# Taps stored by strips, V reloaded by block rows, expert outputs scattered into token order, four routing slots

### What does this kernel compute?

```python
x = x + conv(_ln_c(x), ...)       # deformable 3x3 convolution, 8 images, 256 channels, 64x64
t = _to_tokens(x)                 # 32768 tokens of 256
t = t + ffn(_ln_t(t), ...)        # 8 experts, top 1, capacity 5120 tokens each
x = _from_tokens(t, x)
...
# ffn
idx = jnp.argmax(probs, axis=-1)
pos = (jnp.cumsum(one_hot, axis=0) * one_hot).sum(-1).astype(jnp.int32) - 1
buf = jnp.zeros((E, C, D)).at[idx, pos_safe].set(x, mode='drop')
hmid = jax.nn.relu(jnp.einsum('ecd,edf->ecf', buf, w1) + b1[:, None, :])
ybuf = jnp.einsum('ecf,efd->ecd', hmid, w2) + b2[:, None, :]
y_tok = ybuf[idx, pos_g] * (prb * kept)[:, None]
```

### What does the change do?

Tap weights are stored so that those of one strip lie together, and a strip's taps are loaded by four transfers, one for each group, where one was used. Each block row of V has its own semaphore and is reloaded when its own matmuls have ended. A row of `xe` grows from 256 to 272 floats and carries the number of its token; the experts scatter result rows by that number into the same array in token order, and `combine` loads them as plain blocks. Route has four slots where it had two.

```diff
@@ conv_features
-                        sp.dma_start(taps_t[n, h, :, :, N * c:N * (c + 1)], KB[:, c % 2, :, h]).then_inc(ks_st[c % 2], 16)
+                        for base, size, at, k in strip_pieces(c):
+                            dst = taps_t[n, h, P * PARTS * base:P * PARTS * (base + size)].rearrange(
+                                "(p r w) -> p r w", r=PARTS, w=size)[:, :, N * c + at - base:N * c + at - base + k]
+                            sp.dma_start(dst, KB[:, c % 2, :, h, at:at + k]).then_inc(ks_st[c % 2], 16)
@@ deform
             def image(n, last):
                 for s in range(NS):
                     if s + 2 < NS or not last:
-                        sp.wait_ge(d_mm, n * ROWS + rows_through(KC * s + KC - 1))
-                        sp.sem_inc(passed, 1)
-                        load_values(n + (s + 2) // NS, (s + 2) % NS)
+                        for i in range(len(strips[(s + 2) % NS])):
+                            sp.wait_ge(d_mm, n * ROWS + row_at(s, KC - 1, min(i, len(strips[s]) - 1)) + 1)
+                            sp.sem_inc(passed, 1)
+                            load_values(n + (s + 2) // NS, (s + 2) % NS, i)
...
-                act.dma_start(KT[:, u % 2].rearrange("p g y w -> p g (y w)")[:, :, :size],
-                              parts[n, h, :TR, :, c0:c0 + size]).then_inc(kt_in[u % 2], 16)
+                rows = taps_t[n, h, P * PARTS * c0:P * PARTS * (c0 + size)].rearrange("(g q w) -> g q w", g=GH, w=size)
+                for g in range(GH):
+                    act.dma_start(KT[:, u % 2, g].rearrange("p y w -> p (y w)")[:, :size], rows[g, :TR]) \
+                        .then_inc(kt_in[u % 2], 16)
...
-                if h == 0 and i == 0:
-                    pe.wait_ge(v_in[s % 2], n * V_IMG[s % 2] + 16 * NBX * sum(len(strips[k]) for k in range(s % 2, s + 1, 2)))
+                if h == 0:
+                    pe.wait_ge(v_in[s % 2][i], n * values_in(s % 2, i, NS) + values_in(s % 2, i, s + 1))
@@ route
-        XT = sb("XT", [P, 2, NT, C])
+        XT = sb("XT", [P, SLOTS, NT, ROWW])
...
-                    act.wait_ge(sc_st[c % 2], n * (16 * NT * NCH // 2) + 16 * NT * (c // 2))
+                    act.wait_ge(sc_st[c % SLOTS], scattered(n, c))
...
-                V.tensor_copy(OHALL[:, tiles], OH[:, :NT])
...
+                V.tensor_copy(XT[:, c % SLOTS, :, C], own[:, tiles])
...
-            last(V.tensor_tensor(OHALL[:], OHALL[:], over(first, NTOK), ALU.mult))
-            last(V.tensor_reduce(own[:], OHALL[:], AX.X, ALU.add))
-            last(V.scalar_tensor_tensor(own[:], own[:], float(TM), PALL[:], ALU.mult, ALU.add))
-            last(V.tensor_tensor(yrow[:], own[:], PALL[:], ALU.mult))
@@ experts
-                pool.dma_start(ye[bass.ds(j * TM, TM), :].rearrange("(t p) c -> p t c", p=P), Y[:, s]) \
-                    .then_inc(y_st[s], 16)
+                for t in range(NT):
+                    pool.indirect_dma_start(
+                        out=xe, out_offset=bass.IndirectOffsetOnAxis(ap=ID[:, s, t:t + 1], axis=0),
+                        in_=Y[:, s, t], in_offset=None).then_inc(y_st[s], 16)
...
+                nc.vector.tensor_scalar(EMPTY[:], XR[:, s, :, C], 0.5, None, ALU.is_lt).then_inc(empty, 1)
+                nc.vector.tensor_tensor(EMPTY[:], EMPTY[:], trash[:, s], ALU.mult).then_inc(empty, 1)
+                nc.vector.tensor_tensor(ID[:, s], EMPTY[:], XR[:, s, :, C], ALU.add).then_inc(id_done, 1)
@@ combine
+        rows = y.rearrange("(n c t p) w -> n c p t w", n=B, c=NCH, p=P)[:, :, :, :, :C]
...
+                    sp.wait_ge(t_mm, n * NCH + max(c - 3, 0))
+                    sp.dma_start(YG[:, c % 4], rows[n, c]).then_inc(g_in[c % 4], 16)
...
-                    for t in range(NT):
-                        pool.indirect_dma_start(
-                            out=YG[:, c % 4, t], out_offset=None, in_=ye,
-                            in_offset=bass.IndirectOffsetOnAxis(ap=IDX[:, c % 4, t:t + 1], axis=0)) \
-                            .then_inc(g_in[c % 4], 16)
```

More of the change, by code:

```diff
@@ L33 @@
 PARTS = 3
+STRIP = 3
+ROWW = 272
 def conv_features(nc, x, dw_w, dw_b, om_w, om_b, vp_w, vp_b, ident_d, mean_d, turn_d,
@@ L52, in conv_features @@
     NBY, WP = v_blk.shape[1], v_blk.shape[2]
-    ZB = 2048
+    ZB, EDGE = 9 * ROWW, 2048
     LR = HW // C // NCH
+    SPAN = STRIP * BH * W
     XM = W // (C // H)
@@ L159, in stores, with strip_pieces, tap_stores @@
             return n * (each * NCH // 2) + each * (c // 2)
+        def strip_pieces(c):
+            parts = []
+            for base in range(0, HW, SPAN):
+                size = min(SPAN, HW - base)
+                lo, hi = max(N * c, base), min(N * (c + 1), base + size)
+                if lo < hi:
+                    parts.append((base, size, lo - N * c, hi - lo))
+            return parts
+        def tap_stores(n, c):
+            before = [16 * KC * len(strip_pieces(k)) for k in range(c % 2, NCH, 2)]
+            return n * sum(before) + sum(before[:c // 2])
         def value_rows(c):
@@ L210, in _ @@
                 sp.wait_ge(v_st[k], value_stores(B, k))
-                sp.wait_ge(ks_st[k], 8 * KC * B * NCH)
+                sp.wait_ge(ks_st[k], tap_stores(B, k))
                 sp.wait_ge(om_st[k], 8 * B * NCH)
@@ L225, in _ @@
             last.then_inc(prep, 1)
-            fills = routed_x.shape[0] * C // (B * P * ZB)
-            assert fills * B * P * ZB == routed_x.shape[0] * C and 3 + fills <= NCH
+            fills = routed_x.shape[0] * ROWW // (B * P * ZB)
+            assert fills * B * P * ZB == routed_x.shape[0] * ROWW and 3 + fills <= NCH
             xz = routed_x.rearrange("(b f q) c -> b f (q c)", b=B, f=fills).rearrange(
@@ L250, in fill @@
                     between = vflat[n, side - ends:side - ends + (NBY - 1) * side].rearrange(
-                        "(b z) -> b z", z=side)[:, :2 * ends].rearrange("b (k z) -> b k z", z=ZB)
-                    pads = [(between, zero[:NBY - 1].unsqueeze(1).broadcast_to([NBY - 1, 2 * ends // ZB, ZB]))]
+                        "(b z) -> b z", z=side)[:, :2 * ends].rearrange("b (k z) -> b k z", z=EDGE)
+                    pads = [(between, zero[:NBY - 1, :EDGE].unsqueeze(1).broadcast_to([NBY - 1, 2 * ends // EDGE, EDGE]))]
                 elif c < 3 + fills:
@@ L288, in step @@
                     act.wait_ge(tr_mm, q + 1)
-                    reach(act, ks_st[c % 2], stores(n, c, 16 * KC))
+                    reach(act, ks_st[c % 2], tap_stores(n, c))
                     nc.scalar.activation(KB[:, c % 2, 0], psK[:], ACT.Copy).then_inc(ks_high, 1)
@@ L541, in deform @@
     AB = NPOS // APOS
-    STRIP = 3
     LAST = H - BH * (NBY - 1)
@@ L577, in deform @@
         w_in, sel_done = sem("w_in"), sem("sel_done")
-        v_in = [sem(f"v_in{i}") for i in range(2)]
+        v_in = [[sem(f"v_in{k}_{i}") for i in range(STRIP)] for k in range(2)]
         kt_in = [sem(f"kt_in{i}") for i in range(2)]
@@ L586, in deform @@
         block = ctx.enter_context(nc.Block())
-        V_IMG = [16 * NBX * sum(len(strips[s]) for s in range(k, NS, 2)) for k in range(2)]
-        KT_IMG = 16 * NU // 2
+        KT_IMG = 16 * GH * NU // 2
         A_IMG = NU * AB
@@ L593, in height, with values_in @@
             return BH if by < NBY - 1 else LAST
+        def values_in(k, i, upto):
+            return 16 * NBX * sum(len(strips[s]) > i for s in range(k, upto, 2))
         def row_at(s, h, i):
@@ L620, in _, with load_values @@
             sp.dma_start(opb_sb[:], op_b).then_inc(w_in, 16)
[L622 to L630, removed]
+            def load_values(n, s, i):
+                by = strips[s][i]
+                for bx in range(NBX):
+                    patch = v_blk[n, by, BW * bx:BW * bx + RW].rearrange("x r c -> (x r) c")
+                    sp.dma_start(V[:, s % 2, NBX * i + bx], patch).then_inc(v_in[s % 2][i], 16)
+            for s in range(2):
+                for i in range(len(strips[s])):
+                    load_values(0, s, i)
             def image(n, last):
@@ L716, in _ @@
         def _(act):
-            parts = taps_t.rearrange("n h (g p) r w -> n h (p r) g w", g=GH)
             def load_taps(n, u):
@@ L785, in matrices @@
                 if b == 0:
-                    pe.wait_ge(kt_in[u % 2], n * KT_IMG + 16 * (u // 2 + 1))
+                    pe.wait_ge(kt_in[u % 2], n * KT_IMG + 16 * GH * (u // 2 + 1))
                 nby = blocks_at(u // KC, b)
@@ L1029, in _, with route @@
                     nc.scalar.activation(SC[:], psT[:], ACT.Copy).then_inc(copied, 1)
-def route(nc, x1, gate_w, gate_b, cst, xe, CAP, NJ, tables, yrow, wgt, passed):
+def route(nc, x1, gate_w, gate_b, cst, xe, CAP, NJ, tables, wgt, passed):
     B, C, HW = x1.shape
@@ L1042, in route @@
     KMAX = CAP // TM
+    SLOTS = 4
+    assert NCH % SLOTS == 0
     with ExitStack() as ctx:
@@ L1083, in route @@
         KEEP = sb("KEEP", [P, NT])
-        IDX = sb("IDX", [P, 2, NT], U32)
+        IDX = sb("IDX", [P, SLOTS, NT], U32)
```

(98 more changed lines are left out.)

10 lines of the change are left out of this document (4 added, 6 removed).

### What does the profiler show before the change?

The page is one execution under the profiler, slowest core; times in us unless marked ns, Lnnn a source line. Parts: engine busy times, 40 slices in busy tenths (PEclk is TensorE's granted clock), DMA queues, the critical chain, the costliest instruction groups (busy, mean ns, idle before and its releaser), DMA issues. The chain is left out here.

```text
span 4819.8 us, 96678 instructions
## 1 busy us (share of the span) xinstructions
PE 3883.2 (81%) x33202; PEld 3242.4 (67%) x33202; DVE 2769.4 (57%) x5709; ACT 2157.8 (45%) x3576; POOL 1306.7 (27%) x1237
## 2 busy tenths in 40 slices
PE   7898899897538787787776599999999999996233
PEld 5666666665336555565666589999999999995222
DVE  1799999999724333334666755555555555553222
ACT  2355455554312222221222266666666666664222
POOL 0255455555521111111554400000000000002565
PEclk7999999999757777777555599999999999997555
DMA  4566666664268888885444353444444444444787
GB/s 126 148 182 178 185 189 186 180 184 149 72 168 231 222 227 222 240 224 150 140 139 135 122 174 136 143 156 137 137 154 145 136 146 153 136 141 138 242 251 243
DMA packets 546189, 815.38 MB, mean 169 GB/s; under 512 B 53969, under 2 KB 401758, under 8 KB 540350
## 3 DMA queue, kind: packets, MB, share of 16 engines
q1 hardware_dynamic: 446462, 518.24, 36.5%
q0 software_dynamic: 54000, 171.49, 10.6%
q10 hardware_dynamic: 45408, 121.58, 8.3%
HBM read 491.39 MB, written 319.75 MB: 168 GB/s over the span
## 5 line engine op out<-in xcount | busy, mean ns | idle before, releaser
L1567 DVE TENSOR_TENSOR h_split<-HM,h_split 128x512 fp32r<-128x512 f32 x568 | 386.8, 691 | 481.3 <-ACT h_split L1532 481.3
L1470 PE MATMUL psY<-w_split,h_split 128*128 128x256 f32 x2272 | 634.1, 279 | 0.0
L1550 ACT ACTIVATE HM<-psH,b_sb 128x512 f32<-128x512 f32 x568 | 390.6, 688 | 533.5 <-PE psH L1472 533.5
L1471 PE MATMUL psY<-w_split,h_split 128*128 128x256 f32 x2272 | 628.0, 276 | 0.0
L1472 PE MATMUL psY<-w_split,h_split 128*128 128x256 f32 x2272 | 627.8, 276 | 0.0
L458 DVE SCALAR_TENSOR_TENSOR psF<-XL,dw_sb,psF 128x512 f32<-128x512 f32 x768 | 546.6, 747 | 15.8 <-PE psF L420 14.6
L1457 POOL DMA_DIRECT2D ye<-Y x71 | 54.1, 762 | 1564.5 <-DVE Y L1594 1519.6
L1470 PE MATMUL psH<-x_split,w_split 128*128 128x512 f32 x1136 | 442.0, 389 | 8.6 <-DVE w_split L1567 8.6
L1472 PE MATMUL psH<-x_split,w_split 128*128 128x512 f32 x1136 | 448.2, 395 | 0.0
L1471 PE MATMUL psH<-x_split,w_split 128*128 128x512 f32 x1136 | 445.8, 392 | 0.0
L1471 PEld LDWEIGHTS psY<-w_split,h_split 128*128 128x128 f32 x2272 | 426.9, 188 | 0.0
(11 more groups left out here) (177 smaller groups left out, 7946.5 us busy)
## 6 DMA issues: line engine op xcount, KB each, us to landing
w_sb<-in_w SPq DMA_DIRECT2D x142, 1024.0 KB, 8.1
V<-v_blk SPq DMA_DIRECT2D x704, 120.0 KB, 5.2
taps_t<-KB SPq DMA_DIRECT2D x128, 384.0 KB, 3.4
xe<-zero ACTq DMA_DIRECT2D x40, 1024.0 KB
p_XR<-xe SPq DMA_DIRECT2D x71, 512.0 KB, 4.3
ye<-Y POOLq DMA_DIRECT2D x71, 512.0 KB, 4.4
X<-in_x SPq DMA_DIRECT2D x64, 512.0 KB, 5.3
XC<-x SPq DMA_DIRECT2D x64, 512.0 KB, 4.1
```

What stands on the lines that cost most here:

```text
L1470: nc.tensor.matmul(out, a[0], b[0], start=start, stop=False)
L1471: nc.tensor.matmul(out, a[0], b[1], start=False, stop=False)
L1550: nc.scalar.activation(HM[:, m % HB], psH[:, m % 2], ACT.Relu, bias=B1[:, s, m:m + 1]) \
L1567: return nc.vector.tensor_tensor(part, whole, high, ALU.subtract)
```

### How fast was the old version?

| what | before |
|---|---|
| median of three runs | 4813.44 us (4802.49 to 4825.44) |
| profiled execution, its own time | 4821.38 us |
| span of that profile | 4819.8 us |
| busy TensorE / VectorE / ScalarE / GpSimd | 81% / 57% / 45% / 27% |
| DMA over the span | 815.38 MB, mean 169 GB/s |
| deform, 1440 to 2160 us: DMA | 163.61 MB, mean 227 GB/s |
| granted TensorE clock, 2280 to 2640 us (route) | 0.50 |
| granted TensorE clock, and its busy time, 3000 to 3120 us (experts) | 1.00, 120.00 of 120 us |

### What happened to the run time?

Run time went down by 2.8%.

The kernel after takes 4672.57 us (median; 4670.66 to 4678.32), the kernel before 4811.26 us in the runs beside it: a ratio of 0.9716, 95% interval 0.9691 to 0.9741, or 139 us less. A stage's limits are instructions in the trace: deform from the first psA to the last psP, route from the first to the last write of XT, experts from the first psH to the last Y (each taken at its start), combine from there to the end.

What follows compares the result with a forecast made beforehand. The prediction held the experts bound by a fully busy TensorE and the three stages around them by waits for data. It summed 4813 - 50 - 65 - 50 + 5 to about 4653 us, taken as 4650, range 4550 to 4750.

Steps and rivals of the forecast that it cites:

- the reload of V: Deform: waiting for 8 issues instead of 24 and reloading each block row after its own matmuls saves about 50 us.
- a stand of 6.26 us at an image's start: Deform: TensorE's idle time at the next image's first block row, to be removed, counted as 8 images x 6 us.
- The tap loads: Deform: three more issues of 0.34 us in each of 64 units on ScalarE, up to 65 us, mostly in idle time.
- the slots: Route: four slots remove ScalarE's wait for scatters, worth up to 100 us over about 480 us; 60 us counted.
- the dropped table: Route: dropping the row table was counted as 5 us saved.
- forecast 50 us and at most 85: Combine: plain loads take GpSimd out of the chain; of some 400 us at most 85 go, 50 counted with short rows.
- the bound of 310 GB/s: Combine: rate expected at full DMA share, from 242 GB/s at a share of 0.78, limiting the gain to 85 us.
- the last scatter: Experts: their last scatter, issued in four parts, was counted as some 5 us of cost.
- nothing there shortens: Experts: TensorE is busy 120 of 120 us, so the change acts only on the three stages around them.

### Why the sum of the prediction held although several of its steps failed

The measured outcome, 4672.57 us or 139 us less, has four main causes. Combine loads rows in token order without GpSimd: 102.3 us of the profiled span, and with the gathers put back alone combine took 428.3 us for 317.7. Route has four slots: 60.4 us, and with two it took 472.9 us for 409.7. Deform's taps come in four loads: its gain is 44.9 us, and some 36 us of that were lost again when one load took their place. Against them stand 62.0 us that the experts lost, because new small tiles moved the operands of their matmuls in on-chip memory; with these tiles allocated last the experts took 1616.6 us for 1678.7 and the kernel 4613.28 us.

- **Deform, forecast 50 us by the reload of V.** The size was near the measured 44.9 us by luck, and the mechanism was wrong. The forecast took a stand of 6.26 us at an image's start for a wait for V. That stand is still there (7.13 us where it was read), although V had landed 18.3 us earlier, and with V reloaded by strips again deform became quicker, 800.8 us; why, stays open. In both kernels the stand ends 1.8 to 1.9 us behind a packet on the TensorE's instruction queue. It occurs at six of the eight images, the turns of a loop, and sums to 37.2 us in the kernel before and 41.0 us in the kernel after; the forecast counted eight times 6 us. The misreading had two parts: "issue" was taken for a DMA's landing, and a joined row of 35 issues in 28.19 us for steady issuing. Single issues take some 0.33 us, and the row joined the loads of two strips with a pause of 8 us between them.
- **The tap loads, forecast as up to 65 us of issue on ScalarE, mostly hidden.** They were the gain. With one load of 675 KB the TensorE's stands that end behind an instruction packet sum to 137.0 us, with four of 169 KB to 97.4 us; the granted clock averages 0.757 and 0.783. Eight kernels agree: 131.5 to 137.0 us in the three with one load, 92.3 to 104.8 us in the five with four. Stands whose packet began while a tap load was under way sum to 73.7 to 76.5 us with one load and to 18.7 to 45.8 us with four; the other stands changed little or grew (56.2 to 63.3 us, and 53.3 to 73.5 us). So the large load is what lengthens them; how it does so the records do not show, as they have no time of a packet's request.
- **What the Trainium skill says of this.** In "Runtime: NRT & Kernel Launch", section "Instruction fetch mechanics", it says that an engine's instructions are refilled in blocks of 16 KiB over a DMA queue of its own, that a branch out of the loaded blocks forces a fetch before work goes on, and that the cost of passing a block's end is mostly hidden. The trace agrees on the blocks (packets of 16,384 bytes), and it fits what is said of a branch: it shows a stand of 5.7 to 7.1 us at each of the six turns of the image loop, and none where the loop is left for the last image. On the last point the measurement decides: in the kernel before, beside the six turns, 41 packets ended inside a stand of the TensorE of over 0.8 us, 95.6 us in all.
- **Route, forecast 60 us for the slots and 5 us for the dropped table.** The slots were right in mechanism and size: 60.4 us. The wait of ScalarE for scatters, 188.5 us in 400, vanished and came back as 188.4 us with two slots. The stretch behind route became 2.9 us shorter; no run put the table back, so whether that is the table's work is not shown.
- **Combine, forecast 50 us and at most 85 (by its own terms 0.22 of some 400 us, or 88).** Right in mechanism, too small in size: 102.3 us. The term that failed is the bound of 310 GB/s, made by dividing 242 GB/s by a DMA share of 0.78. After the change 336 GB/s were moved at 0.95 (4440 to 4640 us). A share counts the time that packets are under way, and that time per MB was not fixed: 78.3% of 200 us for 49.0 MB before, 94.9% for 67.2 MB after, so 1.60% and 1.41% for each MB. The Trainium skill, "DMA: Bandwidth & Descriptors", section "SWDGE vs HWDGE vs iDMA", says that transfers issued by GpSimd have their descriptors written by software on it, and those of SyncE and ScalarE by hardware. The time of an issue in the traces fits that, though it does not show who writes a descriptor: 0.94 us for a gather of 128 rows on GpSimd, 0.37 us on SyncE for a load of 512.
- **Experts, forecast 5 us for the last scatter and nothing else.** Wrong: 62.0 us. The step "nothing there shortens" looked only for gains. In this stage the TensorE is busy all the time, so longer matmuls go straight into the stage's length: here each psY matmul began 6.4 ns later behind the one before it, and each psH matmul 5.2 ns, which makes 61 us over 71 tiles.

That the sum came out is luck: two wrong sizes cancelled, as combine gave 52 us more than forecast and the experts took 57 us more.

### What carries over to other kernels?

A stand marked "issue" ahead of a long run of small matmuls should be set against the landings of the data and against the instruction queue before a load is blamed; here smaller loads helped where earlier ones did not. After a change in a stage that the TensorE fills, compare the matmuls' spacing with that of before: three tiles of a few bytes, allocated ahead of the operands, cost 62 us, and allocating them last gave it back. A bound on DMA time made by dividing GB/s by the share of busy time failed here (310 GB/s against 336 measured), because with the new mix of transfers an MB took a smaller share (1.41% of 200 us for 1.60%).

### What did the runs show of the hardware that had not been expected?

- Moving x_split and h_split, with the tiles behind them, by 96 bytes relative to the weights changed the spacing of the fp32r matmuls from 120.8 to 114.3 ns (256 columns) and from 234.0 to 228.9 ns (512 columns), at a granted clock of 1.00 in both kernels; the kernel before had 114.4 and 228.8 ns.
- A stand of 7.13 us in deform was followed by 24 us and more at a granted clock of 0.50, so the matmuls behind it also ran slower: 1.51 us for a block of 64 psD matmuls, against 1.11 us for the one at 1789.94.
- Splitting one load of 675 KB into four of 169 KB, with the same bytes from the same storage, shortened deform from 857.9 to 822.1 us, and only the stands beside a tap load became shorter.
- A stand of 5.7 to 7.1 us came at each of the six turns of the image loop, in the kernel before and in the kernel after, and none where the loop is left.
